# Two-layer transformer on 8 cores: rope halves exchanged by transfers, layer-0 softmax divided after the value product

## The chip, the cores and the metric

The kernel runs on all 8 cores of one Trainium2 chip. Each core works on 2 of the 16 sequences with the same program and there is no traffic between cores. The metric is device time in microseconds of the slowest core. A core has TensorE (PE; PEld is its weight load), VectorE (DVE), ScalarE (ACT), GpSimd (POOL) and SyncE (SP, which here only issues transfers). Each engine runs its own list of instructions strictly in order and waits on semaphores.

## The reference

Two pre-norm layers on x of shape (16, 256, 128), each attention and then a mixture of experts. The part that the change touches is the attention of layer 0:

```
q = lora(x, Wq) ; k = lora(x, Wk) ; v = lora(x, Wv)     # 16 q heads, 4 k/v heads of 64
x1, x2 = q[..., ::2], q[..., 1::2]
q = concat([x1*cos - x2*sin, x1*sin + x2*cos], -1)      # rope; k likewise
attn = softmax(q @ k^T / 8)                             # per head, 256 x 256
out = lora(attn @ v, Wo) ; x = x + out
```

## The kernel before

All tensors are fp32. Products that need accuracy are split into a high and a low part of fp32r and written as three matmuls (`three`: high x low, low x high, high x high), lines 542 to 544. Heads are taken two at a time, since two heads of 64 fill 128 partitions.

Layer-0 attention of the two sequences is a software pipeline over 20 rope chunks, 16 head pairs and 32 heads. Every engine follows a string that was laid out by hand or by a planner (`TENSOR_ORDER`, `SCALAR_ORDER`, `VECTOR_ORDER`, `POOL_ORDER`), one word per step; `pieces_of` unrolls it. The steps are these:

- **roped r** (PE): the projection of chunk r, 128 columns of q or k for 256 tokens. It makes two products of three matmuls each: the chunk itself, and the same chunk with the two halves of each head exchanged (weights `wswap_h`, `wswap_l`). Both go into one PSUM bank of 512 columns. From the fourth chunk on this is always bank 7, so the next chunk waits for spin r.
- **spin r** (DVE, line 1399): the bank times a table of cosines and signed sines, 128x512, to one of four slots of `spun`.
- **sum r, high r, low r** (POOL, lines 1223, 1234 and 1247; for the first three chunks DVE and ACT): the two halves of the slot are added, and the sum is split into high and low.
- **scores p** (PE, line 638): 12 matmuls for the two heads of pair p into two of banks 0 to 3.
- **max i, exps i** (DVE line 1450, ACT line 1069) for head i: maximum of each row, then the exponential, whose row sums are collected in `psums`.
- **inv i, scale i** (DVE line 1461, ACT line 1076; for every fourth head POOL line 1240 takes one of the two tiles): 1/sum, and the probabilities times it.
- **turnp i, probT i** (PE line 547, DVE line 1426): four transposes of head i into bank 4 or 5, and a copy of the bank to SBUF.
- **outs m, pair m** (PE line 674, ACT line 1085): probabilities times values for four heads into bank 6, and its copy to `aT`. outs m+1 waits for pair m.
- **project0** (PE line 686): the output projection of a sequence, after its fourth pair copy (m = 3, m = 7).

During this the experts' weights are loaded: `load0` on POOL's queue (line 1327, 2 MB), pieces of `stage` and `w2_0` on SP's queue (lines 510 and 512), and POOL makes their low parts (line 1264). Then follow the experts of layer 0 (up0, down0), layer 1, and the output.

Of the kernel before, what the change touches and what calls it, by code (L numbers as in the profile page):

```python
# [53 lines left out]
NFAST, NFASTW = 3, 0  # L54
ROPED_BANK = [7, 6, 5]
# [8 lines left out]
SHARED = 4  # L64
# [19 lines left out]
    "foldw xT0 foldw*2 roped*2 foldw roped*2 foldo*2 values roped foldo scores roped scores foldo roped scores "  # L84
    "xT0 turnp*2 roped scores roped turnp*2 roped scores turnp roped outs scores turnp*2 roped scores turnp "
    "values turnp*2 roped scores turnp roped outs scores turnp roped turnp*2 roped scores turnp roped turnp outs "
    "turnp roped scores*2 turnp roped turnp outs turnp roped turnp*2 scores*2 project0*2 scores turnp*2 outs "
# [10 lines left out]

SCALAR_ORDER = (
    "highw*2 ropek highw*2 high*2 foldo high values exps*2 scale*2 exps*2 foldo scale*2 exps*2 scale exps*2 scale "  # L100
    "exps scale*2 exps scale exps scale values exps scale pair scale exps*3 scale*2 exps*2 scale*2 pair scale "
    "exps*3 pair scale*2 exps scale exps scale*2 exps*2 pair exps scale exps scale*3 exps*2 scale exps scale pair "
# [4 lines left out]

VECTOR_ORDER = (
    "side0*4 sumw side0 rows1 sumw side0 sumw spin*2 side1 sumw spin sum*2 spin low side1 low sum spin side1 low "
    "max*2 spin inv max side1 inv spin max side1*2 max probT inv*2 spin max probT spin max inv probT spin max "  # L110
    "probT inv probT inv max spin max inv max inv probT*2 spin inv max probT inv max*2 probT spin inv probT*2 "
    "max*2 inv spin inv*2 max probT spin inv max probT spin probT inv probT max probT spin max inv probT inv*2 "
    "spin max*4 inv spin probT inv probT*2 spin max*3 probT inv*2 probT side0 inv max inv side0*2 probT side0 "
    "probT inv max side0 max inv probT*2 max inv probT side0 inv probT side0 max side0 probT side0 inv side0*2 "
# [8 lines left out]

POOL_ORDER = (
    "root0 loww*3 sum high loww root1 low load0 sum*2 high low sum high*2 scale low*2 foldo sum*2 high low high "
    "low sum foldo scale low1 sum high low sum low1 high low high sum low high scale low sum high low1 sum low1 "
    "scale sum high low*2 sum high low1*3 high low1 sum scale low sum low high low sum low1*2 high low high low1 "
    "scale low1*2 root0 low scale low1 pads1 load1 low1 pads1 clear1 low1*2 scale padv1 root1 root0 rows1*2 padv1 "
    "clear1 root1 rows1*2 root0 root1")
# [46 lines left out]
def transformer_layers(nc, a, out):  # L176
    with ExitStack() as ctx:
# [34 lines left out]
        wswap_h, wswap_l = w13_h[:, 0:NQKV0 - 256], w13_h[:, NQKV0 - 256:2 * (NQKV0 - 256)]  # L212
# [12 lines left out]
        nmax, psums, rsums = sb("nmax", [P, 4, T]), sb("psums", [P, 4, T]), sb("rsums", [P, 4, T])  # L225
# [36 lines left out]
        def k_alone(s, j):  # L262
# [3 lines left out]
              for n in range(NS)]  # L266
# [13 lines left out]
                 for area in (w2_0[:, :, :].rearrange("p c d -> p (c d)"), probs[:, :])]  # L280
# [35 lines left out]
            "high_ready", "low_ready"))  # L316

        scores_psum = [signal(f"scores_psum{b}") for b in range(2)]
        max_ready, exp_ready, rsum_ready, prob_ready, prob_shared, probT_psum, probT_ready, pair_psum, aT0_ready = map(
            signal, ("max_ready", "exp_ready", "rsum_ready", "prob_ready", "prob_shared", "probT_psum", "probT_ready",  # L320
                     "pair_psum", "aT0_ready"))
        attn0_psum, added0 = signal("attn0_psum"), signal("added0")
# [1606 lines left out]
```

## Time and profile before

| | us |
|---|---|
| median of 3 runs (lowest to highest) | 229.72 (229.43 to 230.38) |
| span of the profiled execution, slowest core | 228.5 |
| spans of the 8 cores | 226.5 to 228.5 |
| PE busy | 218.7 (96%) |
| PEld busy | 194.2 (85%) |
| DVE busy | 174.3 (76%) |
| ACT busy | 147.5 (65%) |
| POOL busy | 78.2 (34%) |

The profiled execution is known by its span; its own time with what lies around the span isn't listed apart. The median of the runs stands 1.2 us above the span. The granted clock is 1.00 of full speed in all stretches. Matmuls are pipelined, so the duration of one is longer than its distance to the next, and the distance between two starts is what a matmul costs. The same holds for DVE and ACT, where starts lie closer than durations.

### The profile page before, as it was taken

The page shows a single profiled execution, that of the slowest core. Times are in us where ns is not written, and L with a number is a line of the kernel's source. Part 1 is how long each engine was busy: PE and PEld are TensorE (multiplying, and loading weights), DVE is VectorE, ACT ScalarE, POOL GpSimd, SP SyncE. Part 2 cuts the span into 40 slices and gives each one's busy share as a digit, 9 for nine tenths or more (in the row PEclk, how much of TensorE's full clock was granted, in tenths as well). Part 3 has the DMA queues.
Part 4 walks back from the last instruction along what each step waited for, and adds up shares of the span by engine and source line. Part 5 has one row for each costly group of instructions (what it writes and reads, how often), then busy time and mean ns, then how long its engine had stood idle before and what let it go on. Part 6 is the DMA issues. An engine that isn't in the chain of part 4 may idle for free. (4 is left out here: it accounts for less than half of the span.)

```text
span 228.5 us, 5498 instructions; the slowest of 8 cores (226.5 to 228.5 us)
## 1 busy us (share of the span) xinstructions
PE 218.7 (96%) x1878; PEld 194.2 (85%) x1878; DVE 174.3 (76%) x533; ACT 147.5 (65%) x380; POOL 78.2 (34%) x130
## 2 busy tenths in 40 slices
PE   7998998999999899999999999989999899999995
PEld 5897887788797589999999999966777689899995
DVE  5799999698779972656557067995699899998592
ACT  2558999899879872489634734768767945734420
POOL 5679997999986901100010220011100001000000
PEclk9999999999999999999999999999999999999999
DMA  5899970020300599802500211301000008701950
GB/s 109 249 105 314 357 253 8 3 77 14 98 14 23 189 288 292 278 10 72 225 0 0 49 46 34 153 0 26 23 0 4 3 7 188 182 0 36 243 121 23
DMA packets 7368, 23.53 MB, mean 103 GB/s; under 512 B 1781, under 2 KB 3470, under 8 KB 6574
## 3 DMA queue, kind: packets, MB, share of 16 engines
q1 hardware_dynamic: 6046, 14.90, 25.2%
q0 software_dynamic: 1120, 8.19, 10.7%
q8 instruction: 15, 0.25, 0.4%
q10 hardware_dynamic: 176, 0.09, 0.2%
q14 instruction: 11, 0.09, 0.1%
HBM read 22.07 MB, written 0.33 MB: 98 GB/s over the span
## 5 line engine op out<-in xcount | busy, mean ns | idle before, releaser
L1110 ACT ACTIVATE h_area<-bank,b 128x256 f32<-128x256 f32 x64 | 25.5, 474 | 22.8 <-PE bank L730 11.6
L730 PE MATMUL bank<-w,h_area 128*128 128x128 f32 x256 | 32.5, 275 | 0.0
L1069 ACT ACTIVATE probs<-bank,nmax 128x256 f32<-128x256 f32 x64 | 29.4, 469 | 4.2 <-DVE nmax L1450 3.8
L730 PEld LDWEIGHTS bank<-w,h_area 128*128 128x128 f32 x256 | 30.6, 192 | 0.0
L1155 ACT ACTIVATE k_area<-bank,b 128x256 f32<-128x256 f32 x34 | 15.8, 474 | 18.1 <-PE bank L544 16.5
L1207 POOL TENSOR_TENSOR rstd<-var,minus_half 128x2 f32<-128x2 f32 x8 | 5.6, 704 | 62.1 <-DVE var L1368 62.1
L542 PE MATMUL bank<-xT_l,w_h 128*128 128x256 f32 x88 | 26.2, 298 | 0.5 <-DVE w L1745 0.5
L1076 ACT ACTIVATE probs<-probs,rsums 128x256 f32<-128x256 f32 x56 | 24.9, 506 | 1.4 <-DVE rsums L1461 1.3
L544 PE MATMUL bank<-xT_h,w_h 128*128 128x256 f32 x88 | 24.8, 282 | 0.0
L1450 DVE TENSOR_REDUCE nmax<-bank 128x2 f32<-128x512 f32 x32 | 21.1, 679 | 2.7 <-PE bank L638 2.7
L1127 ACT ACTIVATE probs<-bank 128x512 f32<-128x512 f32 x32 | 18.5, 598 | 7.0 <-PE bank L827 5.7
L542 PE MATMUL bank<-xT_l,w_0h 128*128 128x256 f32 x64 | 19.9, 311 | 0.0
L543 PE MATMUL bank<-xT_h,w_l 128*128 128x256 f32 x68 | 19.2, 282 | 0.0
L547 PE MATMUL bank<-ident,probs 128*128 128x128 f32 x128 | 18.3, 278 | 0.6 <-ACT probs L1076 0.6
L544 PE MATMUL bank<-xT_h,w_0h 128*128 128x256 f32 x64 | 18.1, 282 | 0.0
L542 PEld LDWEIGHTS bank<-xT_l,w_h 128*128 128x128 f32 x88 | 16.8, 191 | 1.5 <-DVE w L1745 0.9
L543 PE MATMUL bank<-xT_h,w_0l 128*128 128x256 f32 x64 | 18.0, 282 | 0.0
L547 PEld LDWEIGHTS bank<-ident,probs 128*128 128x128 f32 x128 | 13.9, 140 | 3.9 <-ACT probs L1076 2.0
L1723 DVE TENSOR_REDUCE k_area<-bank 128x2 fp32r<-128x512 f32 x16 | 10.8, 687 | 8.3 <-PE bank L795 8.2
L928 PE MATMUL bank<-w,h_area 128*128 128x128 f32 x136 | 17.0, 275 | 0.0
L544 PEld LDWEIGHTS bank<-xT_h,w_h 128*128 128x128 f32 x88 | 16.7, 190 | 0.0
L928 PEld LDWEIGHTS bank<-w,h_area 128*128 128x128 f32 x136 | 16.1, 192 | 0.0
(225 smaller groups left out, 573.5 us busy)
## 6 DMA issues: line engine op xcount, KB each, us to landing
w_h<-in_w POOLq DMA_DIRECT2D x1, 2176.0 KB, 12.2
stage<-in_w SPq DMA_DIRECT2D x4, 544.0 KB, 10.1
stage<-in_w SPq DMA_DIRECT2D x4, 512.0 KB, 7.2
w<-in_w SPq DMA_DIRECT2D x1, 2048.0 KB, 21.0
w_0h<-in_w POOLq DMA_DIRECT2D x1, 2048.0 KB, 16.3
w_0l<-cw_rows SPq DMA_DIRECT2D x8, 256.0 KB, 5.5
wqkv<-in_zeros POOLq DMA_DIRECT2D x1, 1536.0 KB, 17.5
wqkv<-cw_rows SPq DMA_DIRECT2D x6, 256.0 KB, 5.2
```

Of the source, the lines that this page charges most:

```text
L542: pe.matmul(dst, lh, rl, start=True, stop=False)
L543: pe.matmul(dst, ll, rh, start=False, stop=False)
L544: return pe.matmul(dst, lh, rh, start=False, stop=True)
L547: return pe.transpose(dst, block_in, ident[:, :])
L730: mm = pe.matmul(bank[4 + ee % 2][:, t * D:(t + 1) * D], hT[:, (ee % 2) * 4 + c, t * P:(t + 1) * P], w2_0[:, 4 * (ee % E0) + c, :], start= ...
L928: mm = pe.matmul(down_out(s, t), h1T[:, x % 4, j, t * P:(t + 1) * P], w2_1[:, c, :], start=(n == 0 and (s == 1 or t == 0)), stop=last, ski ...
L1069: act.activation(prob[:, i % 4, t, :], s_bank(i)[:, t * S:(t + 1) * S], ACT.Exp, bias=nmax[:, i % 4, t:t + 1], accum_out=psums[:, i % 4, t ...
L1076: act.activation(prob[:, i % 4, t, :], prob[:, i % 4, t, :], ACT.Copy, scale=rsums[:, i % 4, t:t + 1]).then_inc(prob_ready, 1)
L1110: act.activation(hT[:, c % 8, :], bank[n % 2][:, c % 2 * S:(c % 2 + 1) * S], ACT.Gelu, bias=b1_0[:, c % C0:c % C0 + 1]).then_inc(hid0_read ...
L1127: act.activation(probT1[:, u % NP1, :, :].rearrange("p k s -> p (k s)"), bank[u % 2][:, :], ACT.Exp).then_inc(exp1_ready, 1)
L1155: act.activation(silu1[:, q % 3, :], bank[UP1_BANK[q % 3]][:, 0:S], ACT.Silu, bias=b13[:, 0, c:c + 1]).then_inc(silu_ready, 1)
L1450: dve.tensor_reduce(nmax[:, i % 4, :], s_bank(i)[:, :].rearrange("p (t s) -> p t s", t=T), AX_X, ALU.max, negate=True).then_inc(max_ready, 1)
```

## The change

1. Of the 20 rope chunks only the first four (`NSWAP = 4`) still make the second product. For the other 16 PE makes one product of three matmuls. spin multiplies the same 256 columns twice, by cosines and by signed sines. Then SP copies the sine half to `swung` with neighbouring partitions exchanged, in two transfers of 64 partitions x 1 KB (`swing`), and POOL's sum takes `swung` in place of the second half. The heads' columns stay interleaved, so the exchange is between even and odd partitions.
2. Probabilities stay unnormalised. inv works once for four heads. SP writes the 4 x 256 reciprocals of a group to memory (`sums`, element by element, transposed) and reads them back, each row repeated over 64 partitions (`rows`, two transfers). Pair m is now a DVE multiplication of bank 6 by these rows. The scale steps of ACT and POOL and the pair copy of ACT are gone.
3. ACT takes 12 of the 32 probT copies.
4. Weights with exchanged halves are made for 512 columns only, by ACT and POOL. `w2_0` is loaded in four parts. All four orders are laid anew and SP gets one (`SYNC_ORDER`).

```diff
-                    three(dst[:, 0:S], wqkv0_h[:, c:c + P], wqkv0_l[:, c:c + P], xT_h[:, s, :], xT_l[:, s, :])
-                    c = swap_at(c)
-                    mm = three(dst[:, S:2 * S], wswap_h[:, c:c + P], wswap_l[:, c:c + P], xT_h[:, s, :], xT_l[:, s, :])
+                    mm = three(dst[:, 0:S], wqkv0_h[:, c:c + P], wqkv0_l[:, c:c + P], xT_h[:, s, :], xT_l[:, s, :])
+                    if swapped(r):
+                        mm = three(dst[:, S:2 * S], wswap_h[:, c:c + P], wswap_l[:, c:c + P], xT_h[:, s, :],
+                                   xT_l[:, s, :])
...
+                def swing(r):
+                    sp.wait_ge(spun_ready, r + 1)
+                    for half in range(2):
+                        sp.dma_start(swung[half:P:2, r % 4, :].bitcast(F32), spun[1 - half:P:2, r % 4, 1, :])\
+                            .then_inc(swung_ready[r % 4], 16)
+
+                def store_sums(m):
+                    sp.wait_ge(rsum_ready, m + 1)
+                    sp.dma_start(sum_rows[m].rearrange("i (t p) -> p i t", p=P), rsums[:, m % 2], ...)
+
+                def load_rows(m):
+                    sp.wait_ge(sums_stored[m % 2], 16 * (m // 2 + 1))
+                    if m >= NROWS:
+                        sp.wait_ge(aT0_ready, m - NROWS + 1)
+                    for b in range(2):
+                        sp.dma_start(rsum_rows[HD * b:HD * (b + 1), m % NROWS, :].rearrange("p (q s) -> p q s", q=2),
+                                     sum_rows[m][b:4:2, :].partition_broadcast(HD))
...
-                def scale_prob(i):
-                    act.wait_ge(rsum_ready, i + 1)
-                    for t in range(T - 1 if by_pool(i) else T):
-                        act.activation(prob[:, i % 4, t, :], prob[:, i % 4, t, :], ACT.Copy,
-                                       scale=rsums[:, i % 4, t:t + 1]).then_inc(prob_ready, 1)
-
-                def copy_pair(m):
-                    act.wait_ge(pair_psum, m + 1)
+                def copy_probT(i):
+                    act.wait_ge(probT_psum, i + 1)
...
+                    else:
+                        pool.wait_ge(*swung_in(r))
+                        total = pool.tensor_tensor(rope_sum[:, r % 4, :], spun[:, r % 4, 0, :],
+                                                   swung[:, r % 4, :].bitcast(F32), ALU.subtract)
...
+                def divide_pair(m):
+                    dve.wait_ge(pair_psum, m + 1)
+                    dve.wait_ge(rsum_loaded[m % NROWS], 32 * (m // NROWS + 1))
...
+                    dve.tensor_tensor(aT[:, j:j + 2, :].rearrange("p n s -> p (n s)"), bank[6][:, :],
+                                      rsum_rows[:, m % NROWS, :], ALU.mult).then_inc(aT0_ready, 1)
...
-                def invert0(i):
-                    dve.wait_ge(exp_ready, 2 * (i + 1))
+                def invert0(m):
+                    dve.wait_ge(exp_ready, 8 * (m + 1))
...
+SYNC_ORDER = (
+    "swing stage swing*2 w2_0 swing*2 sums swing rows sums swing*2 sums swing stage rows swing rows sums swing*4 "
+    "w2_0*3 stage rows swing*2 sums*2 rows stage rows sums rows sums rows stage*5")
```

Three places of the new orders. First SP's queue. Before, two pieces of `stage` and all of `w2_0` follow the constants, and the next transfers wait for low parts (names: `w1_0` and `w2_0` are the experts' weights in memory, `b2_0` and `b2_1` biases):

```order
L504 DMA b2_0<-in_b2_0 8x128 [waits zeroed]
L505 DMA b2_1<-in_b2_1 65x128
L510 DMA stage<-in_w1_0 128x1024 x2
L512 DMA w2_0<-in_w2_0 128x4096
L510 DMA stage<-in_w1_0 128x1024 [waits low_made] x2
L510 DMA stage<-in_wqkv1 128x384 [waits low_made]
L510 DMA stage<-in_w13 128x1088 [waits low_made] x4
L514 DMA w2_1<-in_w2_1 128x2176 [waits added0]
```

Now, around the end of the first sequence (`w13_h<-rope_area` is a swing, here the second half of r = 17; `sum_rows3` holds the reciprocals of heads 12 to 15; `w2_1<-sum_rows3` loads them as rows):

```order
L538 DMA w13_h<-rope_area 64x256 [waits spun_ready]
L538 DMA w13_h<-rope_area 64x256
L567 DMA w2_0<-in_w2_0 128x1024 x3
L532 DMA stage<-in_w1_0 128x1024 [waits low_made]
L553 DMA w2_1<-sum_rows3 64x2x256 [waits aT0_ready,sums_stored1]
L553 DMA w2_1<-sum_rows3 64x2x256
L538 DMA w13_h<-rope_area 64x256 [waits spun_ready]
L538 DMA w13_h<-rope_area 64x256
L538 DMA w13_h<-rope_area 64x256 [waits spun_ready]
L538 DMA w13_h<-rope_area 64x256
L544 DMA sum_rows4<-rsums 128x8x1 [waits rsum_ready]
L544 DMA sum_rows5<-rsums 128x8x1 [waits rsum_ready]
```

Four large pieces, 2 MB, now stand between swing 17 and rows 3, and swings 18 and 19 stand behind them. Second, DVE near the end of the first sequence. Before (`nmax` is a max step, `rsums` an inv, the copies are probT):

```order
L1426 COPY h_area<-bank4 128x512
L1399 TENSOR_TENSOR rope_area<-bank7,k_area 128x512
L1450 TENSOR_REDUCE nmax<-bank0 128x2
L1450 TENSOR_REDUCE nmax<-bank1 128x2
L1450 TENSOR_REDUCE nmax<-bank2 128x2
L1426 COPY probs<-bank4 128x512
L1461 RECIPROCAL rsums<-psums 128x2 x2
```

Now, from spin 19 on (line 1494 is pair 3, line 1518 the inv of heads 20 to 23):

```order
L1456 TENSOR_TENSOR rope_area<-bank7,k_area 128x512
L1494 TENSOR_TENSOR aT_area<-bank6,w2_1 128x512 [waits rsum_loaded0,pair_psum]
L1518 RECIPROCAL rsums<-psums 128x8 [waits sums_stored1,exp_ready]
L1510 TENSOR_REDUCE nmax<-bank0 128x2 [waits exp_ready,scores_psum0]
L1510 TENSOR_REDUCE nmax<-bank1 128x2 [waits exp_ready,scores_psum1]
L1510 TENSOR_REDUCE nmax<-bank2 128x2 [waits exp_ready,scores_psum0]
L1483 COPY probs<-bank5 128x512 [waits pair_psum,probT_psum]
```

The pair step has moved from ACT into DVE's list, waits there for rows that a transfer brings (`rsum_loaded0`), and the maxima and copies of the second sequence stand behind it.

## Rows read from the trace of the kernel before

**Rows 1.** First line of the page.

```profile
span 228.5 us, 5498 instructions; the slowest of 8 cores (226.5 to 228.5 us)
```

**Rows 2.** Busy times by stretch: PE, PEld, DVE, ACT, POOL, clock, DMA share, GB/s.

```profile
15.60:40.00 24.40, 22.64 (x211) 18.96 (x212) 23.68 (x52) 22.32 (x75) 22.55 (x33) 1.00 0.71 224
40.00:76.00 36.00, 35.53 (x335) 28.57 (x332) 29.94 (x71) 32.13 (x110) 32.81 (x56) 1.00 0.12 36
```

**Rows 3.** PE in order of time: start, duration, line; chunk 8, outs, scores, turns.

```profile
29.47 0.28 PE L542 MATMUL bank<-xT_l,w_h 128*128 128x256 f32 x1
29.59 0.28 PE L543 MATMUL bank<-xT_h,w_h 128*128 128x256 f32 x1
...
29.92 1.95 PE L674 MATMUL bank<-h_area,v_area 128*64 128x256 f32 x16
31.79 0.98 PE L638 MATMUL bank<-kT_area,w_l 64*128 64x256 f32 x12
32.70 1.09 PE L547 MATMUL bank<-ident,probs 128*128 128x128 f32 x8
33.55 0.36 PE L542 MATMUL bank<-xT_l,wqkv 128*128 128x256 f32 x1
```

**Rows 4.** DVE in order of time, the same stretch.

```profile
27.19 0.16 DVE L1461 RECIPROCAL rsums<-psums 128x2 f32<-128x2 f32 x1
27.26 0.67 DVE L1426 COPY h_area<-bank 128x512 f32<-128x512 f32 x1
27.85 0.68 DVE L1399 TENSOR_TENSOR rope_area<-bank,k_area 128x512 f32<-128x512 f32 x1
28.45 0.68 DVE L1450 TENSOR_REDUCE nmax<-bank 128x2 f32<-128x512 f32 x1
```

**Rows 5.** Groups of instructions: busy us, mean ns, idle before and releaser.

```profile
L1076 ACT ACTIVATE probs<-probs,rsums 128x256 f32<-128x256 f32 x56 | 24.9, 506 | 1.4 <-DVE rsums L1461 1.3
L1223 POOL TENSOR_TENSOR k_area<-rope_area 128x256 f32<-128x256 f32 x17 | 12.5, 741 | 1.7 <-DVE rope_area L1399 1.6
...
L1426 DVE COPY probs<-bank 128x512 f32<-128x512 f32 x16 | 10.8, 680 | 0.3 <-PE bank L547 0.2
...
L1085 ACT ACTIVATE aT_area<-bank 128x512 f32<-128x512 f32 x8 | 4.8, 595 | 0.4 <-PE bank L674 0.4
L1461 DVE RECIPROCAL rsums<-psums 128x2 f32<-128x2 f32 x32 | 4.6, 153 | 0.1
```

**Rows 6.** PE's waits from 15.6 to 89.6 us: total, times, longest.

```profile
PE bank L638 <- POOL w_l L1247: 0.8, 1, 0.8
PE bank L547 <- ACT probs L1076: 0.6, 2, 0.3
```

**Rows 7.** DMA issues: count, KB each, median us from issue to landing.

```profile
stage<-in_w SPq DMA_DIRECT2D x4, 512.0 KB, 7.2
...
w_0l<-cw_rows SPq DMA_DIRECT2D x8, 256.0 KB, 5.5
...
w<-in_x SPq DMA_DIRECT2D x2, 128.0 KB, 3.9
...
wqkv<-kT_area SPq DMA_DIRECT2D x4, 64.0 KB, 2.5
...
cw_rows<-cwT SPq DMA_DIRECT2D x2, 32.0 KB, 2.1
```

**Rows 8.** DMA queues of the page: packets, MB, share of 16 engines' span.

```profile
q1 hardware_dynamic: 6046, 14.90, 25.2%
...
q10 hardware_dynamic: 176, 0.09, 0.2%
```

**Rows 9.** PE in order of time at the end of the attention.

```profile
84.32 0.39 PE L542 MATMUL bank<-xT_l,w_0h 128*128 128x256 f32 x1
...
85.13 2.01 PE L686 MATMUL bank<-wo,aT_area 128*128 128x128 f32 x16
86.97 1.06 PE L730 MATMUL bank<-w,h_area 128*128 128x128 f32 x8
87.87 1.95 PE L686 MATMUL bank<-wo,aT_area 128*128 128x128 f32 x16
```

More of the change, by code:

```diff
@@ L54 @@
 NFAST, NFASTW = 3, 0
+NSWAP = 4
+NROWS = 3
 ROPED_BANK = [7, 6, 5]
@@ L63 @@
 FOLDW_BANK = (0, 1, 2, 4)
-SHARED = 4
+HEADS_BY_ACT = tuple(i for i in range(NS * NQ) if i % 8 in (1, 4, 7))
 V_AT, XT_AT = NR + 2, NR - 3
@@ L108 @@
-VECTOR_ORDER = (
[L109 to L114, printed above, removed]
[8 rows of a table removed]
@@ L124 @@
-POOL_ORDER = (
[L125 to L129, printed above, removed]
+    "foldw xT0 foldw*2 roped*4 foldw roped values scores roped scores roped foldo*2 turnp xT0 scores turnp roped "
@@ new lines @@
+    "foldo*2 roped scores roped turnp*2 roped scores turnp*2 outs scores turnp roped turnp scores values turnp*2 "
+    "roped scores turnp*2 roped outs roped turnp*2 roped scores*2 roped turnp*2 outs roped turnp scores*2 turnp*2 "
+    "roped outs turnp*2 roped scores*2 turnp*2 project0*2 turnp*2 scores outs turnp turn2 scores turnp*2 outs "
[9 rows of a table added]
+SCALAR_ORDER = (
+    "highw*2 ropek highw high*3 highw values exps*2 foldo exps*2 probT exps*3 foldo probT exps*5 probT values "
[4 rows of a table added]
+VECTOR_ORDER = (
+    "side0*4 sumw side0*2 sumw*2 side1 spin*3 sum*2 spin side1 sum low*2 sumw spin max side1 low spin max*2 spin "
+    "side1 max side1*2 max spin inv max spin probT spin max probT*2 max*2 probT spin max inv max*2 spin probT inv "
+    "max pair probT spin max*3 spin probT*2 inv spin probT spin max*2 pair spin max probT max spin pair probT inv "
+    "max*3 spin max probT rows1 probT spin pair inv max*3 probT max probT side0*4 inv max*2 side0 probT pair "
[9 rows of a table added]
@@ L383, in weight_piece, with with_swap, highs_before, by_pairs @@
             first, width = WPIECES[n]
-            plain = slice(first, first + width)
-            if n == 2:
-                first, width = first + 256, width - 256
-            return plain, slice(first, first + width), slice(swap_at(first), swap_at(first) + width)
-        def by_halves(w):
-            return w.rearrange("p (h a d) -> p h a d", a=2, d=HALF)
+            return slice(first, first + width)
+        def with_swap(n):
+            return WPIECES[n][0] < WS
+        def highs_before(n):
+            return sum(2 if with_swap(k) else 1 for k in range(n))
+        def by_pairs(w):
+            return w.rearrange("p (d a) -> p d a", a=2)
         def high_low(r):
@@ L410, in probT, with by_act, copied @@
             return probT_of[i // 4 % 2][:, i % 4]
-        def by_pool(i):
-            return i % SHARED == SHARED - 1
-        def scaled(i):
-            return (T * (i + 1) - (i + 1) // SHARED, (i + 1) // SHARED)
+        def by_act(i):
+            return i in HEADS_BY_ACT
+        def copied(i):
+            n = sum(by_act(k) for k in range(i + 1))
+            return (probT_shared, n) if by_act(i) else (probT_ready, i + 1 - n)
         def pair_of(p):
@@ L505, in _, with load_stage @@
                 sp.dma_start(b2_1[0:2 * E1 + 1, :], a["b2_1"]).then_inc(consts_loaded, 16)
-                for n, (_, _, src, width) in enumerate(pieces):
+                def load_stage(n):
+                    _, _, src, width = pieces[n]
                     if n >= 2:
@@ L510, in _ @@
                     sp.dma_start(stage[:, n % 2, 0:width], src).then_inc(stage_loaded[n % 2], 16)
-                    if n == 1:
-                        sp.dma_start(w2_0[:, :, :], a["w2_0"]).then_inc(w2_0_loaded, 16)
+                def swing(r):
[5 more added lines that the diff above has]
+                    sp.wait_ge(rsum_ready, m + 1)
+                    sp.dma_start(sum_rows[m].rearrange("i (t p) -> p i t", p=P), rsums[:, m % 2], allow_slow_non_contiguous=True)                        .then_inc(sums_stored[m % 2], 16)
+                def load_rows(m):
[4 more added lines that the diff above has]
+                        sp.dma_start(rsum_rows[HD * b:HD * (b + 1), m % NROWS, :].rearrange("p (q s) -> p q s", q=2),
+                                     sum_rows[m][b:4:2, :].partition_broadcast(HD))                            .then_inc(rsum_loaded[m % NROWS], 16)
+                for what, n in pieces_of(SYNC_ORDER):
+                    if what == "sums":
+                        store_sums(n)
+                    if what == "rows":
+                        load_rows(n)
+                    if what == "stage":
+                        load_stage(n)
+                    if what == "swing":
+                        swing(NSWAP + n)
+                    if what == "w2_0":
+                        c = slice(n * C0 // 4, (n + 1) * C0 // 4)
+                        sp.dma_start(w2_0[:, c, :], a["w2_0"][:, c, :]).then_inc(w2_0_loaded, 16)
                 sp.wait_ge(added0, NS)
@@ L661, in outputs0 @@
                 def outputs0(m):
-                    pe.wait_ge(probT_ready, 4 * m + 4)
+                    for i in range(4 * m + 3, 4 * m - 1, -1):
+                        if i == 4 * m + 3 or by_act(i) != by_act(i + 1):
+                            pe.wait_ge(*copied(i))
                     pe.wait_ge(v0_ready, 2 * m // (NQ // 2) + 1)
@@ L1172, in _ @@
                         exps(n)
-                    if what == "scale":
-                        scale_prob(n)
-                    if what == "pair":
-                        copy_pair(n)
+                    if what == "probT":
+                        copy_probT(HEADS_BY_ACT[n])
                     if what == "langs0":
@@ L1330, in _ @@
                         rope_sums(NFAST + n)
-                    if what == "scale":
-                        scale_prob(n)
                     if what == "high":
@@ L1807, in _ @@
                         sum_weights(n)
-                    if what == "loww":
-                        low_weights(n)
                     if what == "spin":
@@ L1816, in _ @@
                     if what == "probT":
-                        copy_probT(n)
+                        copy_probT([i for i in range(NS * NQ) if not by_act(i)][n])
+                    if what == "pair":
+                        divide_pair(n)
                     if what == "max":
```

138 lines of the change are left out of this document (70 added, 68 removed), and 44 rows, old and new, of tables (SCALAR_ORDER, TENSOR_ORDER, VECTOR_ORDER).

## The prediction

> **What bounds the kernel now.** I read the first line of the page, then the busy times by stretch, then PE and DVE in order of time, and last the waits. The span is 228.5 us [rows 1] and the median of the runs 229.7, so 1.2 us lie around the span; I reckon on the span and add 1.2. The attention of layer 0 runs from the first scores at 15.6 us to the last project0, which begins at 87.9 us [rows 9]. In its first part, up to 40 us, DVE is busy for 23.68 of 24.40 us, and POOL and ACT for over 22 [rows 2]: four engines at the limit, DVE the fullest. From 40 to 76 us DVE falls to 29.9 of 36 and PE stays at 35.5 [rows 2]. A busy PE says little by itself, since matmuls overlap, so the starts count: outs at 29.92, scores at 31.79, turns at 32.70, the next chunk at 33.55, each as soon as the one before has been issued [rows 3]. PE's waits are small; the two largest are 0.8 us for a low part from POOL and 0.6 us for scaled probabilities [rows 6]. So DVE sets the pace of the first part and PE that of the second, and what follows depends on the end of the attention.
>
> **What goes, by engine.** PE: a matmul of a chunk costs 0.12 us from start to start (29.47 to 29.59) [rows 3], and 16 chunks lose 3 each: 48 x 0.12 = 5.8 us. DVE: 12 probT copies at 0.59 us (27.26 to 27.85) [rows 4], where the row of 16 copies [rows 5] is half of the 32, are 7.1, and 24 of 32 reciprocals at 0.07 (27.19 to 27.26) are 1.7; eight pair multiplications come in, which like spin read a bank and a table and write 512 columns, at 0.60 (27.85 to 28.45) [rows 4], 4.8 us. DVE loses 4.0. ACT loses 24.9 us of scaling and 4.8 of pair copies, and gains 12 copies at 0.595, 7.1 us [rows 5]: a loss of 22.6, so it no longer bounds anything. POOL loses its eight scalings and the exchanged weights of two pieces, and gains no work.
>
> **What of it reaches the end.** The split at the place where DVE hands over to PE, max 15 in the order: by then DVE has 5 copies and 9 reciprocals fewer and one pair more, 5 x 0.59 + 9 x 0.07 - 0.60 = 3.0 us. After it PE has 7 chunks to go, 7 x 0.36 = 2.5 us. Together 5.5, near the 5.8 of PE alone; I take 5.5. A head no longer needs inverse and scaling before it is turned, so PE's 0.6 us of waits for scaled probabilities go too [rows 6]. The wait of 0.8 us for POOL I leave standing, since POOL's sum now waits for a transfer.
>
> **What the transfers cost.** No row shows any of the three, so each is bounded by neighbours [rows 7].
> A swing is two transfers of 64 KB within the core. Below: 2.5 us, the transfer of 64 KB from `kT_area`. Above: 7.2 us, 512 KB loads in the crowded stretch. I take 2.5 outside of that stretch. PE runs some five chunks ahead of the scores that need them, so it is hidden; without that cover each late chunk costs PE its lateness.
> A store of reciprocals is 128 x 8 single values. Below: 2.1 us, a store of 32 KB in long rows. Above: if each of 1,024 values is a packet at the mean price of q1, 25.2% of 16 x 228.5 us over 6,046 packets = 152 ns, it adds 1,024 x 152 ns / 16 = 9.7 us and takes 11.8. With q10's price, 0.2% of the same over 176 packets = 42 ns, it adds 2.7 and takes 4.8 [rows 8]. I take 4.8: q10's packets are about 0.5 KB, the smallest of the two and so nearest.
> [...]
> A load of rows is two transfers of 128 KB. Below 2.1 (the store just named), above 5.5 (256 KB of repeated rows, eight at once); I take 3.9, the row of 128 KB.
>
> Where do they stand on the path? At two places, by the orders.
> (a) *pair 3.* Swing 17, then 2.1 MB of `w2_0` and `stage`, then rows 3 stand on SP's queue. The stretch to 40 us moved 224 GB/s at a share of 0.71 [rows 2], 315 GB/s when full, so the large pieces take 6.7 us. From the end of chunk 17: spin 0.7, 6.7, rows 2.5 to 3.9 (their own part of 3.9 overlaps the pieces), multiplication 0.7: 10.6 to 12.0. PE's work until project0 needs pair 3: 4 scores at 0.91, 7 turns at 0.43, one outs at 1.87 [rows 3], 2 chunks at 0.5: 9.5. It waits 1.1 to 2.5 us; I take 1.6. DVE waits in the same time with maxima and copies queued behind, for which PE waits, not twice.
> (b) *pair 7.* From the inverse of the last four heads: store 4.8, first half of the rows issued 0.6 (an estimate from issues of about half a microsecond), rows 3.9, multiplication 0.7: 10.0. PE in the meantime, after pair 5 (0.6): outs 6 and 7 at 1.87, two turns 0.85 [rows 3], four up0 at 0.81 (84.32 to 85.13) and a down0 of 0.9 (86.97 to 87.87) [rows 9]: 9.3. It waits 0.7; bounds 0 and, with 11.8 and 5.5, 9.3.
> Pairs 0, 1, 2, 4 to 6 have some ten DVE steps of 0.6 us between inverse and multiplication, 6 us or more, and outs stands later for them; I cost them at nothing, covered by these steps.
> Weights of exchanged halves that are no longer made free ACT and POOL at the start. I cost that at nothing, since DVE's list, full from 15.6 us on [rows 2], has the same steps to do; were DVE not full, it would be a gain.
>
> Sum: -5.5 - 0.6 + 1.6 + 0.7 = -3.8 us. Span 224.7, time **225.9 us**.
>
> **The rivals.**
> *The transfers are hidden entirely.* For it: the orders put ten steps between a store and its use; against it: 2.1 MB ahead of rows 3. Then -5.8 - 0.6 = -6.4: 223.3 us. Chance 0.17.
> *No change: the swings are late in the crowded stretch.* Up to 40 us the DMA engines are full for 0.71 of the time [rows 2], and chunks 5 to 8 need their swings there. At 7.2 us, issue 0.9 and POOL's three steps (at most 3 x 0.74) [rows 5], 10.3 us, against some 8 us of PE's work from chunk 6 to the scores of pair 4 (a scores, three turns, three chunks, four folds, another scores) PE waits 2.3, once, as all later chunks move along. With 0.7 more at each later crowding: -3.8 + 3.0 = -0.8: 228.9. Chance 0.13.
> *Slower: the stores of single values.* SP issues in order and the rows wait for the store, so a slow store holds the swings behind it and the pair step holds DVE. It decides through pair 7: store 11.8 and rows 5.5 make PE wait 9.3 instead of 0.7, -3.8 + 8.6 = +4.8: 234.5. With rows at 3.9 the wait is the store less 4.1 us, and the rest of the sum is -4.5, so the kernel becomes slower from a store of 8.6 us on. For it: it is one packet per value; against it: q10's small packets cost 42 ns [rows 8]. Chance 0.20.
> The Trainium skill, page "DMA: Bandwidth & Descriptors", section "Specifications", has pieces under 512 B as read-modify-write, which would speak for this rival; no row of before shows such a store.
> That the change doesn't do what it says is excluded by the orders: 16 chunks have three matmuls.
>
> **How the numbers follow.** Forecast: 0.50. Half a per cent, 1.15 us, is about what can be told from no change here: from 228.6 to 230.9. Forecast and first rival are faster, 0.67; the second is the same, 0.13; the third slower, 0.20. Below, the range takes in the first rival and 2 us for the part behind the attention, whose order is also new and which I can't price: 221.2. Above it reaches past the second rival toward the third, to 232.5, leaving half of that one out. The forecast's own range is 223.3 to 228.
>
> **What would show it.** In the profile after: 72 matmuls in place of 120 in the chunks; the last project0 beginning near 84 us in place of 87.9; ACT under two thirds busy from 15.6 to 40; no wait of PE for a scaled probability; one wait of 1 to 2 us before the first project0; stores landing in about 5 us, swings in 2.5 to 4. It is wrong if stores take 8.6 us or more, if POOL's sums wait for swings by more than 3 us in all at PE's cost, or if the attention ends 4 us earlier and the end of the kernel does not.

## The result and the profile after

The changed kernel takes 333.58 us (median of four runs, 331.36 to 342.11) against 229.78 us in the runs beside it: a ratio of 1.448, with a 95% interval of 1.441 to 1.455. Some executions, whatever the kernel, fall into a second state with a lower granted clock and a longer time; ratios here leave them out, medians and ranges do not. The prediction was 225.9 us with a range up to 232.5. It was wrong in sign, and far outside of its range.

First the page's head, cut to the span, the busy times of the engines, the granted clock and the queues; [rows 1, 8] stand against it.

```profile
span 329.6 us, 5370 instructions; the slowest of 8 cores (323.3 to 329.6 us)
...
PE 235.5 (71%) x1830; PEld 206.2 (63%) x1830; DVE 172.3 (52%) x505; ACT 126.5 (38%) x326; POOL 69.0 (21%) x120
...
PEclk9977697858569957676557599999999999999999
...
q1 hardware_dynamic: 19662, 19.13, 32.3%
```

The work went as the change says: PE has 1,830 matmuls in place of 1,878, the 48 that were to go. No engine is busy for more than 71%, so the time went into waiting. The busy times by stretch say where (columns as in [rows 2]):

```profile
15.60:40.00 24.40, 16.66 (x122) 14.72 (x122) 14.46 (x26) 9.89 (x34) 11.21 (x17) 0.72 0.58 170
40.00:76.00 36.00, 20.88 (x154) 16.38 (x154) 15.36 (x28) 11.74 (x45) 13.78 (x22) 0.77 0.95 59
28.60:33.00 4.40, 0.40 (x4) 0.43 (x6) 0.00 (x0) 0.00 (x0) 1.91 (x3) 0.50 0.90 275
33.00:45.60 12.60, 12.57 (x100) 10.53 (x99) 8.11 (x14) 6.44 (x25) 8.28 (x13) 0.77 0.07 13
37.00:38.00 1.00, 1.00 (x7) 0.78 (x8) 1.00 (x3) 1.00 (x5) 0.56 (x2) 0.50 0.39 131
52.00:64.00 12.00, 6.10 (x38) 4.27 (x36) 3.81 (x7) 3.44 (x13) 0.00 (x0) 0.80 1.16 9
162.00:175.70 13.70, 6.48 (x31) 4.78 (x32) 2.82 (x15) 0.90 (x3) 0.00 (x0) 0.52 0.00 0
76.00:190.00 114.00, 53.06 (x354) 41.96 (x353) 29.18 (x82) 23.28 (x78) 23.70 (x41) 0.68 0.42 85
190.00:329.60 139.60, 132.00 (x1142) 122.46 (x1141) 101.92 (x341) 76.56 (x160) 11.10 (x22) 1.00 0.24 67
```

In [rows 2] PE made 546 matmuls between 15.6 and 76 us; here it makes 276. All of the loss lies in the attention of layer 0. The part behind it takes 140.3 us from the start of the last project0 matmul to the end (189.3 to 329.6), 139.0 before. While PE waits, its granted clock falls: 0.50 from 28.6 to 33 us, the lower level of 1.2 GHz, where PE was busy for 0.40 us of 4.4; and 1.00 again, 2.4 GHz, from 190 us on. The lower clock comes behind the waits and makes them dearer: PE is busy for 235.5 us in place of 218.7 with 48 matmuls fewer. It doesn't begin them.

The last project0 stands at the end of this stretch; the row gives the first and the last start of its 64 matmuls; in [rows 9] the last 16 of them begin at 87.87:

```profile
L741 PE MATMUL bank<-wo,aT_area x64: 275/275/582, 101.6 to 189.3; 128*128 128x128 f32 x64
```

The waits of POOL, DVE and SP (total us, times, longest), each from its engine's view, name three transfers:

```profile
POOL k_area L1285 <- DMA w_h<-rope_area: 51.6, 6, 16.6
...
DVE aT_area L1494 <- DMA w<-sum_rows: 40.6, 5, 23.4
DVE rsums L1518 <- DMA sum_rows<-rsums: 23.7, 2, 14.7
...
SPq L553 <- DMA sum_rows<-rsums: 81.5, 6, 23.7
```

The view of DMA issues has the rows' median from issue to landing, and that of `stage`, for which [rows 7] have 7.2:

```profile
stage<-in_w SPq DMA_DIRECT2D x4, 512.0 KB, 12.4
...
w<-sum_rows SPq DMA_DIRECT2D x16, 128.0 KB, 7.4
```

`w_h<-rope_area` is the swing, `sum_rows<-rsums` the store of reciprocals, `w<-sum_rows` the rows. SP waits 81.5 us for stores. Its own list in order of time shows how long one takes: SP issues `w<-sum_rows` as soon as the store of that group has landed.

```profile
28.66 0.69 SPq L544 DMA_DIRECT2D sum_rows<-rsums  x1
35.94 1.10 SPq L538 DMA_DIRECT2D w_h<-rope_area  x2
45.60 1.83 SPq L553 DMA_DIRECT2D w<-sum_rows  x2
47.47 0.59 SPq L544 DMA_DIRECT2D sum_rows<-rsums  x1
48.11 2.51 SPq L538 DMA_DIRECT2D w_h<-rope_area  x4
...
64.75 1.29 SPq L553 DMA_DIRECT2D w<-sum_rows  x2
...
124.75 0.60 SPq L544 DMA_DIRECT2D sum_rows<-rsums  x1
147.84 3.44 SPq L553 DMA_DIRECT2D w<-sum_rows  x2
151.32 0.64 SPq L544 DMA_DIRECT2D sum_rows<-rsums  x1
175.75 1.23 SPq L553 DMA_DIRECT2D w<-sum_rows  x2
```

From 28.66 to 45.60 and from 47.47 to 64.75 are 17 us each; the last two stores take 23 and 24 us. In most of the first and of the last store nothing moves: from 33 to 45.6 us the DMA engines are busy for 0.07 of the time, and from 162 to 175.7 us not at all (the table by stretch). In these two it is not the carrying of the 1,024 values that lasts, but the report that they have been written. The store of 47.47 differs: from 52 to 64 us packets count as under way throughout (a share of 1.16), while 9 GB/s move.

POOL in order of time shows the second half of the damage:

```profile
46.24 0.73 POOL L1285 TENSOR_TENSOR k_area<-rope_area,w_h 128x256 f32<-128x256 f32 x1 [2.08 <-DMA w_h<-rope_area]
...
48.19 0.73 POOL L1320 TENSOR_TENSOR w_0l<-stage,w_0h 128x256 fp32r<-128x256 f32 x1
65.54 0.72 POOL L1285 TENSOR_TENSOR k_area<-rope_area,w_h 128x256 f32<-128x256 f32 x1 [16.62 <-DMA w_h<-rope_area]
```

The sum of 65.54 waits 16.6 us for a swing issued at 48.11, a transfer within the core. It comes at 65.5, just behind the store issued ahead of it at 47.47. The sum of 46.24 shows that the data had come long before: its swing was issued at 35.94, behind the store of 28.66, and its 128 KB moved between 37 and 38 us (131 GB/s; nothing in the microsecond before and the one behind). POOL had it only at 46.24, 0.6 us after that store had landed. So the swing doesn't wait for its turn on the DMA engines; its report comes late. A swing issued with no store under way, at 16.67, was there when POOL came to its sum at 19.96. The Trainium skill, page "DMA: Bandwidth & Descriptors", section "Queues, rings and completion order", says that a transfer's semaphore increment is a strongly ordered write that lands only after every earlier write of the same DMA engine, across its queues. The trace agrees: each of the two swings arrives just behind the store issued ahead of it, at 45.6 and at 64.75 us. All these transfers stand in SP's queue; no run shows a store and a swing on different ones.

### The profile page after: what moved, and what is told of

The parts are those of the page before. It is cut to its first block and busy times, and to the rows that moved or that the text cites. A ratio compares the mean times of both kernels' runs of the same rounds, so it can differ in the third digit from the quotient of the medians.

```text
span 329.6 us, 5370 instructions; the slowest of 8 cores (323.3 to 329.6 us)
## 1 busy us (share of the span) xinstructions
PE 235.5 (71%) x1830; PEld 206.2 (63%) x1830; DVE 172.3 (52%) x505; ACT 126.5 (38%) x326; POOL 69.0 (21%) x120
## 2 busy tenths in 40 slices
DMA packets 20984, 27.76 MB, mean 84 GB/s; under 512 B 10917, under 2 KB 16702, under 8 KB 20318
## 5 line engine op out<-in xcount | busy, mean ns | idle before, releaser
L694 PE MATMUL bank<-kT_area,w_l 64*128 64x256 f32 x192 | 20.0, 355 | 21.8 <-POOL w_l L1303 11.4
L729 PE MATMUL bank<-probs,v_area 128*64 128x256 f32 x64 | 13.2, 583 | 28.5 <-DVE probs L1483 21.8
L1494 DVE TENSOR_TENSOR aT_area<-bank,w 128x512 f32<-128x512 f32 x8 | 5.5, 689 | 51.7 <-DMA w<-sum_rows 40.6
L694 PEld LDWEIGHTS bank<-kT_area,w_l 64*128 64x128 f32 x192 | 16.6, 244 | 24.9 <-POOL w_l L1303 12.4
L786 PE MATMUL bank<-w,h_area 128*128 128x128 f32 x256 | 32.0, 275 | 0.0
L786 PEld LDWEIGHTS bank<-w,h_area 128*128 128x128 f32 x256 | 30.4, 192 | 0.0
L729 PEld LDWEIGHTS bank<-probs,v_area 128*64 128x64 f32 x64 | 6.8, 211 | 33.4 <-issue 33.1
L1285 POOL TENSOR_TENSOR k_area<-rope_area,w_h 128x256 f32<-128x256 f32 x16 | 11.6, 729 | 56.7 <-DMA w_h<-rope_area 51.6
L597 PE MATMUL bank<-xT_l,w_h 128*128 128x256 f32 x72 | 21.7, 301 | 0.5 <-DVE w L1802 0.5
L1456 DVE TENSOR_TENSOR rope_area<-bank,k_area 128x512 f32<-128x512 f32 x20 | 13.5, 684 | 13.5 <-PE bank L599 12.0
```

What stands on the lines that cost most here:

```text
L597: pe.matmul(dst, lh, rl, start=True, stop=False)
L694: mm = pe.matmul(s_bank(2 * p + b)[:, t * S:(t + 1) * S], qT[rows, n, x, t * P:(t + 1) * P], kT[rows, s, c, y, :], start=(k == 0), stop=(k ...
L729: mm = pe.matmul(bank[6][HD * b:HD * (b + 1), p % 2 * S:(p % 2 + 1) * S], v0[:, s, k, 2 * c + b, :], probT(2 * p + b)[:, k, :], start=(k = ...
L786: mm = pe.matmul(bank[4 + ee % 2][:, t * D:(t + 1) * D], hT[:, (ee % 2) * 4 + c, t * P:(t + 1) * P], w2_0[:, 4 * (ee % E0) + c, :], start= ...
```

## The experiments

Theory A: the store of single values takes 17 to 24 us to complete, what waits for it waits that long, and swings issued behind it too. Rival B: the swings themselves are the cost. Rival C: the new orders or the removed work. Four runs take the store apart.

**No store.** The eight stores are left out.

```diff
-    sp.dma_start(sum_rows[m]..., rsums[:, m % 2], ...).then_inc(sums_stored[m % 2], 16)
-    sp.wait_ge(sums_stored[m % 2], 16 * (m // 2 + 1))
-    ... sum_rows[m][b:4:2, :].partition_broadcast(HD)
+    ... a["zeros"][0:2 * S]...partition_broadcast(HD)
```

> Theory A (the store of 1,024 single values takes 17 to 24 us to complete, SP's rows and DVE's pair steps wait for it, and the swings issued after it land only with it): the eight stores are left out, and the rows are loaded from an input of zeros as soon as the inverses are there, so the pairs are multiplied by zeros. The swings stay as they are. Expected 225 to 245 us. Rival B (the swings themselves are the cost, above all in the crowded stretch): over 300 us. Rival C (the new orders or the single product are the cost): over 300 us as well.

Measured 260.49 us (260.28 to 260.70). 73 of the 104 us lost are the store's, which neither B nor C allows; but A had 245 at most, so there is a second cost of about 30 us.

**Stores that nobody waits for.** Eight slots for `rsums`, and no wait for `sums_stored` in load_rows and invert0.

> The eight stores are issued at the same places, but nothing waits for them: each has its own slot of reciprocals, and the rows are loaded from an input of zeros, so the pairs are multiplied by zeros. If the cost is only that the rows and the inverses wait for the store, as in the time without the store, 225 to 245 us. If, as theory A has it, the swings and rows issued while a store is under way are also told to be there only with it, a large part of the loss stays: 270 to 320 us, with POOL waiting for swings by 30 us or more in all. Rival B: over 320 us.

Measured 345.00 us (342.49 to 353.55), above the 270 to 320 of theory A: taking the waits away gives nothing back. By the number alone this is rival B's, but the run without stores has the same swings and takes 85 us less. POOL's wait for swings explains it:

```profile
POOL k_area L1284 <- DMA w_h<-rope_area: 58.5, 6, 17.0
```

That is more than the 51.6 us of the changed kernel. DVE waits longer too, for rows that here are zeros and depend on no store, 58.2 us in place of 40.6; and SP itself is held in an issue that otherwise takes 0.6 us:

```profile
DVE aT_area L1493 <- DMA w<-in_zeros: 58.2, 6, 23.5
```

```profile
147.57 19.15 SPq L544 DMA_DIRECT2D sum_rows<-rsums  x1
```

So the waits for the store, which the prediction counted, are one way by which it stops the work. Whatever is issued behind it on SP's queue, swings, rows and later issues, is held up as another. The shares of the three are not separated.

**The same 4 KB in 128 pieces of 32 bytes.**

```diff
-    sp.dma_start(sum_rows[m].rearrange("i (t p) -> p i t", p=P), rsums[:, m % 2], ...)
+    sp.dma_start(sum_rows[m].rearrange("i s -> (i s)").rearrange("(p c) -> p c", p=P), rsums[:, m % 2]...)
```

> The store writes the same 4 KB as 128 pieces of 32 bytes (eight neighbouring values of one partition) in place of 1,024 of 4 bytes, so the rows hold the reciprocals in another order. All waits stay. Theory A, with the number of pieces as the price: the store is done in 2.5 to 5 us and the kernel takes 228 to 250 us. If the size in bytes or the way to memory were the price and not the pieces: 17 us and more again, and over 310 us.

Measured 257.13 us (256.05 to 258.21), ratio 1.113 (1.092 to 1.133): no slower than without any store, though 7 us above the 250 expected.

**1,024 single values, 64 bytes apart.**

```diff
+    spread = [nc.dram_tensor(f"spread{m}", (P, 8, 16), F32, ...) ...]
-    sp.dma_start(sum_rows[m]..., rsums[:, m % 2], ...)
+    sp.dma_start(spread[m][:, :, 0:1], rsums[:, m % 2]..., ...)
```

> The store writes the 1,024 single values 64 bytes apart from each other, so that no two fall into the same 64 bytes; the rows are loaded from an input of zeros after the store is done, so the pairs are multiplied by zeros. If the price lies in many small writes that fall into the same short stretch of memory, the store is done in well under 10 us and the kernel takes under 270 us. If it lies in the number of single values, 15 to 25 us per store and over 310 us.

Measured 278.25 us (275.82 to 280.67). The views of DMA issues of these two runs give the median from issue to landing, first the pieces of 32 bytes:

```profile
sum_rows<-rsums SPq DMA_DIRECT2D x8, 4.0 KB, 4.9
```

and then the single values 64 bytes apart:

```profile
spread<-rsums SPq DMA_DIRECT2D x8, 4.0 KB, 6.7
```

```profile
DMA to landing us min/median/max: 5.3/6.7/24.7
```

The number of pieces alone thus gives 6.7 us in the median, and seven of the eight stores land in 5.3 to 9.3 us. Side by side, the quieter stores take 17 us instead. The eighth store here took 24.7 us, as long as the slowest of the values side by side: it was issued at 89.98, behind a load of 2.1 MB issued on POOL at 88.72. So the traffic can decide too. The kernel's time is 8 us over what was expected. The Trainium skill, page "DMA: Bandwidth & Descriptors", section "Specifications", has pieces under 512 B as read-modify-write. Repeated changes of one short stretch of memory that wait for each other would fit the difference; the runs show the difference, not this cause.

**The store turned first.** VectorE transposes 32x32 blocks of the reciprocals, and SP writes rows of 128 bytes. This computes the whole reference.

```diff
-    dve.reciprocal(rsums[:, m % 2], psums[:, m % 2])
+    dve.reciprocal(rsums[:, 0:4 * T], psums[:, m % 2]...)
+    dve.transpose(rsumT[:, m % 2], rsums[:, :])
...
+    for b in range(4):
+        sp.dma_start(sum_rows[m].rearrange("i (t c j) -> c (i t) j", t=T, c=4)[b], rsumT[32 * b:32 * b + 4 * T, m % 2, :])
```

> VectorE turns the reciprocals in blocks of 32x32 behind the inverse, and the store writes 32 pieces of 128 bytes (four transfers of eight) in place of 1,024 of 4; rows and all waits stay, and the whole computation is done. Theory A (the completion of the single-value store is what costs): about as without the store and as with 32-byte pieces, 250 to 262 us, against 333.6; the store lands in 2 to 4 us where the traffic is small. If the waiting for any store to memory were the price, whatever its pieces: over 300 us.

Measured 258.05 us (256.18 to 260.15), ratio 1.121 (1.112 to 1.130), as expected. All runs below are built on it, or have no store.

**The second cost.** First without swings (`swing` issues nothing, the sum subtracts `spun[:, r % 4, 1, :]`).

> As the run with the turned store, but the swings are left out: the sums subtract the second product in place, without the exchange of the halves, so the rope of 16 chunks is not the reference's. What is left of the loss after the stores (256 to 260 us against 229.7 before) is then put to the test. Theory A2 (the swings, late above all in the crowded stretch from 18 to 31 us, hold POOL's sums and so PE): 230 to 240 us. Rival (the rows and the pair steps that wait for them carry the rest): 248 us or more.

Measured 246.12 us (244.41 to 247.84), ratio 1.070: between the two, so neither the swings nor the rows carry it alone. PE's waits in this run name what remains:

```profile
PE bank L742 <- DVE aT_area L1495: 7.0, 1, 7.0
PE bank L730 <- DVE aT_area L1495: 4.6, 1, 4.6
```

L742 is project0, L730 outs: the last pairs wait for their rows.

**Swings by an instruction.** VectorE exchanges neighbouring partitions in place; the whole computation is done.

```diff
+    if not swapped(r):
+        dve.wait_ge(spun_ready, r + 1)
+        dve.stream_shuffle(spun[:, r % 4, 1, :], spun[:, r % 4, 1, :], [k ^ 1 for k in range(32)])
...
-    for half in range(2):
-        sp.dma_start(swung[half:P:2, r % 4, :]..., spun[1 - half:P:2, r % 4, 1, :])
```

> As the run with the turned store, but the 32 swing transfers are replaced by one instruction of VectorE for each of the 16 chunks, which exchanges neighbouring partitions of 128x256 in place behind the spin; the whole computation is done. The price of that instruction isn't known from the traces: a 128x512 spin takes 0.68 us, so an estimate is 0.35 to 0.7 us, 6 to 11 us more on VectorE. Theory A2 (the late swings cost about 10 us in the crowded stretch and some more later): 238 to 252 us, faster than with swings. If the swings are not the cost: 256 us or more.

Measured 248.31 us (247.67 to 250.02), ratio 1.081 (1.076 to 1.086): the swings as transfers cost 9.7 us even with a fast store. The groups of DVE give the price of both new instructions (busy us, mean ns):

```profile
L1463 DVE STREAM_SHUFFLE rope_area<-rope_area 128x256 f32<-128x256 f32 x16 | 7.1, 442 | 0.0
...
L1530 DVE STREAM_TRANSPOSE rsumT<-rsums 128x32 f32<-128x32 f32 x8 | 1.7, 211 | 0.3
```

**Shorter packets in front of the swings.** With swings as transfers, the 2 MB load at their side is issued as eight with rows of 2 KB.

```diff
-    pool.dma_start(w1_0h[:, :], a["w1_0"])
+    for k in range(8):
+        c = slice(k * C0 * P // 8, (k + 1) * C0 * P // 8)
+        pool.dma_start(w1_0h[:, c], a["w1_0"][:, c])
```

> As the run with the turned store and with the swings as transfers, but the load of w1_0 that runs beside the swings from 18 to 31 us is issued as eight transfers with rows of 2 KB in place of one with rows of 16 KB, so that a swing's packets stand behind shorter ones. The whole computation is done. If the length of the packets in front is what delays the swings of that stretch (11.5 us from issue to landing): 4 to 7 us instead, POOL waits 3 us or less at one sum, and the kernel takes 250 to 254 us against 258. If it is the share of the DMA engines alone: the same lateness and 256 us or more; POOL's seven more issues could also cost it 4 us, 260 to 262.

Measured 261.41 us (255.59 to 267.63), not the time expected, and too scattered for a finer reading. In the run with the turned store POOL waited, from 16 to 36 us, for swings:

```profile
POOL k_area L1289 <- DMA w_h<-rope_area: 10.0, 1, 10.0
```

and with the shorter rows, in the same stretch:

```profile
POOL k_area L1289 <- DMA w_h<-rope_area: 2.8, 2, 2.5
```

Swing 5 comes 8.3 us after its issue (19.54 to 27.87) in place of 12.1 (19.75 to 31.85), where 4 to 7 were expected. But the eight issues take POOL 4.4 us: they spread the load over time as well as shorten its rows, and POOL, busy with them, comes to its sums later and waits less. Which of the two made the swing earlier isn't separated. The two lowest times, 255.6 and 257.1, are no lower than those of the turned store (256.2 and 256.5).

**Loads out of the way of the rows.** On top of the exchange by VectorE:

```diff
 SYNC_ORDER:  + "w2_0*4" in front of the first step, - "w2_0", "w2_0*3" further on
 POOL_ORDER:  - "load1", "clear1" where they stood,  + "load1 clear1" behind pads1
+    pool.wait_ge(rsum_loaded[1], 32 * 3)     # in load_experts1
```

> As the run with the exchange by VectorE and the turned store, but the large loads are taken out of the way of the rows: w2_0 (2.1 MB) is loaded at the start of SP's list, and POOL's load of w13 and its zero fill (4.3 MB together) wait until the rows of the last pair have landed. The whole computation is done. In the run before this one the last two stores took some 11 us each in that traffic and PE waited 9 to 12 us for pairs 6 and 7 and the last project0. Theory A3 (stores and rows are late because of those loads): 234 to 240 us. Rival (the round trip through memory is long by itself): 245 us or more.

Measured 235.17 us (234.61 to 235.72), ratio 1.024 (1.022 to 1.026): 13.1 us less. PE's waits for pairs, 5.1 and 4.3 us in the run ahead of it, are down to 0.2. SP's wait for stores fell from 14.1 us,

```profile
SPq L554 <- DMA sum_rows<-rsumT: 14.1, 3, 9.7
```

to

```profile
SPq L554 <- DMA sum_rows<-rsumT: 6.8, 3, 4.8
```

Next, four more copies are given to ScalarE (heads 2, 5, 10 and 13):

> As the run with the exchange by VectorE, turned store and late loads, and in addition the copies of the turned probabilities of heads 2, 5, 10 and 13 go from VectorE to ScalarE, 4 x 0.6 us off the engine that is full up to 40 us. The whole computation is done. If VectorE sets the pace there: 1.5 to 2.5 us less than the run with all but this. If not: the same within 1 us.

Measured 236.55 us (235.72 to 237.69), ratio 1.031: 1.4 us more than without them, a miss. Relieving VectorE of these copies doesn't help.

**What is left if transfers are free.** No swings, no stores, rows loaded once.

> Neither swings nor stores, and the rows are loaded once, early, from zeros, so that no pair waits: the rope of 16 chunks and the attention outputs of layer 0 are not the reference's. What is left of the change are the single products, the unscaled probabilities, the pair steps and the new orders. If only the transfers cost: 222 to 228 us, near the 223.3 that the prediction gave for hidden transfers. Rival C (the new orders or the removed work itself cost): 235 us or more.

Measured 231.38 us (229.41 to 231.88), ratio 1.0044 (1.0005 to 1.0084). This is neither of the expected ranges, and it strikes at the first rival of the prediction too: with every transfer hidden the change gains nothing. The last project0 ends 1.8 us earlier on the mean of the cores (86.5 in place of 88.3, starts of its last matmul), not 6.4. On the slowest core:

```profile
L735 PE MATMUL bank<-wo,aT_area x64: 275/275/275, 60.8 to 86.8; 128*128 128x128 f32 x64
```

Part of the reason stands ahead of the attention. The value products are 16 matmuls, in two stretches, before:

```profile
0.00:15.60 15.60, 1.57 (x12) 1.51 (x12) 1.00 0.74 161
15.60:90.00 74.40, 0.80 (x5) 0.52 (x4) 1.00 0.47 145
```

and in this run:

```profile
0.00:15.60 15.60, 0.00 (x0) 0.00 (x0) 1.00 0.77 170
15.60:90.00 74.40, 2.53 (x16) 2.48 (x16) 0.98 0.63 166
```

The new order moves 1.7 us of busy PE from the time before 15.6 us into the attention. The first scores come no earlier without them: 16.27 us here on the page's core, 15.62 before.

Behind the attention some cores lose time again. Core 2, the slowest, takes 142.3 us from the last project0 to the end, core 3 takes 138.8. Core 2 has, at 145 to 155 us,

```profile
145.00:150.00 5.00, 3.24 (x23) 3.06 (x22) 4.55 (x15) 3.89 (x6) 1.27 (x2) 0.88 0.00 0
150.00:155.00 5.00, 4.91 (x38) 4.17 (x37) 3.63 (x11) 2.72 (x6) 0.00 (x0) 0.77 0.63 213
```

where core 3 with the same 3.24 us of busy PE keeps a clock of 1.00. PE waits there 1.8 us in a row for probabilities of ACT (L877), on all eight cores; the clock falls from 145 to 155 us on cores 0 to 2 alone. Inside the attention the clock falls on some cores too, from 20 to 25 us, but it explains little: core 3, at 1.00 there, has its last project0 at 86.0, 2.6 us earlier than before.

**The old order behind the attention.** The run above and the one with the late loads, each with the orders of PE, ACT and DVE of the kernel before from the last project0, probT and pair on.

> As the run without swings, stores and row loads in the attention (so the rope of 16 chunks and the attention outputs of layer 0 are not the reference's), but TensorE, ScalarE and VectorE take their steps behind the attention in the order of the kernel before. In that run the attention ended 1.9 us earlier than before and the part behind it took 138.8 to 142.3 us instead of 138.9 to 139.2, with the granted clock down to 0.77 to 0.88 on some cores at 145 to 155 us. If the new order behind the attention causes that fall: no fall, a part of 139 us on all cores, and 226 to 228 us, the gain that free transfers leave. If not: 230 to 232 us again.

Measured 230.30 us (229.73 to 233.94), ratio 1.001 (0.998 to 1.004). The fall is gone on all eight cores; on the slowest:

```profile
145.00:150.00 5.00, 3.98 (x31) 3.44 (x30) 4.59 (x14) 2.33 (x4) 1.27 (x2) 1.00 0.02 3
```

and all cores take 140.3 to 140.7 us for this part. That is still 1.4 more than before, since at the seam PE waits 1.6 us for a normalised tile. So the expected 226 to 228 isn't reached: 1.8 us earlier, 1.4 us given back.

> The run with the exchange by VectorE, the turned store and the late loads, with the order of the kernel before behind the attention; the whole computation is done. Theory as for the run above: 1 to 2 us less than 235.2, so 233 to 234. If the order behind the attention does not matter: 235 us.

Measured 237.20 us (236.35 to 239.31), ratio 1.032 (1.026 to 1.038): a miss. The part behind the attention takes 140.3 to 143.9 us on the eight cores, 139.0 to 142.1 in the run with the late loads: at the seam PE waits 1.5 us for a normalised tile and 1.6 for the residual.

> As the run just named, but only the first six of the 16 chunks are exchanged by VectorE (those that stand in the crowded stretch), the other ten by transfers, which in a quiet stretch land in 1.3 to 2 us; VectorE is spared 10 x 0.44 us. The whole computation is done. If VectorE's exchange is what delays the first project0 (64.0 us against 61.8 before): it comes at 61 to 62.5 us, and the kernel takes 230 to 232 us. If the ten transfers bring new waits: 234 us or more.

Measured 241.41 us (237.71 to 252.39): the gain is missed; new waits and 234 or more, the alternative expected, is what came. Even the two lowest times, 237.7 and 238.6, are above the 235.2 of the run with the late loads. The swings' transfers, now issued between 39 and 66 us, do land fast, though not in 1.3 us:

```profile
DMA to landing us min/median/max: 1.8/1.9/3.1
```

But POOL still waits 9.5 us for them in four waits, and the first project0 begins at 63.6 to 67.0 us on the eight cores. No run beat the kernel before; the best that computes everything is the one with the late loads.

## Why the prediction was wrong, step by step

- **The counts held.** 48 matmuls, the scale steps and the pair copies are gone, and ACT is far from any limit (9.89 of 24.4 us). No step failed there.
- **The store of reciprocals was taken at 4.8 us, bounds 2.1 to 11.8; it takes 17 to 24.** This is the step that failed. The lower bound was a store of 32 KB in long rows; the upper one and the value chosen added what a packet occupies on a DMA engine. One packet per value was right: the kernel with its stores has 10,917 packets under 512 B, without them 2,597, a difference of 1,040 for each of the eight. But in the first and the last store the engines are idle for some 12 of 17 and 14 of 24 us, which no price per packet counts. What the runs show to lengthen it is the layout of the values and the traffic beside them.
- **Pairs 0, 1, 2 and 4 to 6 were costed at nothing,** covered by some 6 us of DVE steps. With a store of 17 us no such cover holds: DVE waits 40.6 us for rows and 23.7 for slots of `rsums`.
- **The slower rival named a part of the right mechanism, the waiting** ("a slow store holds the swings behind it and the pair step holds DVE") and its point of decision, 8.6 us, was passed. Its price was off, 234.5 in place of 333.6: it counted one pair at the end, not eight stores, and did not see that swings and rows issued behind a store are reported only with it. The turned store, which removes this alone, gives 75.5 us back.
- **A load of rows was taken at 3.9 us, bounds 2.1 to 5.5;** its median was 7.4. With stores in pieces of 32 bytes it was 5.3, with turned ones 4.2, and 3.9 with the large loads out of the way as well. With no store, and rows of zeros, it was 8.4, so the stores aren't all of it. Mis-sized by the company that it keeps.
- **Swings at 2.5 us** are near outside of the crowd (a transfer took 1.9 us in the median and 3.1 at most in the last run). In the crowded stretch the second rival had 7.2 us as the most; with the turned store swing 5 took some 12 us and POOL stood idle for 10.0. The rival's 2.3 us should have been nearer 10: 9.7 is what the exchange by VectorE saves, its own 7.1 us on VectorE already counted.
- **"Together 5.5" reach the end** was mis-sized too: with all transfers out of the way 1.8 us reach the end of the attention and none the end of the kernel. The sum looked at what PE loses and left out what the new order puts in its place, among them 1.7 us of value products.
- **What stays open:** why a store of single values side by side takes up to three times as long as one spread over 64-byte steps; whether swings on another queue than the stores would still be late; and which of DVE, POOL and PE takes the rest of the 5.5 us.

## What to carry to other kernels

Price a transfer to memory by when its completion arrives, not by what its packets occupy; a store with single values as pieces is a case of its own, and a 32x32 transpose on VectorE ahead of it (0.2 us here) turns it into one that lands in 2 to 3 us where little else moves (77.88 to 80.05 in the run with the late loads) and in 8 to 10 beside large ones (94.45 to 102.62 with the turned store alone). Before putting a transfer into a pipeline, look for everything that is issued behind it on the same queue, its own small transfers too, since they may be reported only with it. A saving on the fullest engine is worth what the new order leaves of it: run the change once with its new costs taken out before paying for them.

## What the hardware showed that was not expected

- 1,024 values of 4 bytes: 17 to 24 us side by side, 6.7 us (median) at 64-byte steps, and once 24.7 in heavy traffic; the same 4 KB in 32-byte pieces 4.9 us (median), 2.4 and 2.6 in the quiet stretch from 41 to 48 us, and up to 10.8 in traffic.
- A swing within the core, issued behind such a store, moved its 128 KB within 37 to 38 us and was there for POOL only at 46.24, 0.6 us after the store had landed; taking away every wait for the store made the kernel no faster (345.0 us).
- VectorE exchanges neighbouring partitions of 128x256 fp32 in 0.44 us in place (mean duration); a multiplication of twice the columns, 128x512, takes 0.68.
- Two cores with the same pause of PE, 1.8 us, and the same busy time, 3.24 of 5 us, got different clocks: 0.88 and then 0.77, and 1.00 throughout; the pause is there on all eight cores, the fall on three. From the last project0 to the end the one took 3.5 us longer.
